# Vision-transformer block: the feed-forward pass works on two groups of four images, and the coupling is made on ScalarE

**Profile.** The page is one execution under the profiler, slowest core; times in us unless marked ns, Lnnn a source line. Parts: engine busy times, 40 slices in busy tenths (PEclk is TensorE's granted clock), DMA queues, the critical chain, the costliest instruction groups (busy, mean ns, idle before and its releaser), DMA issues.

```text
span 4065.1 us, 84521 instructions
## 1 busy us (share of the span) xinstructions
PE 3857.1 (95%) x29966; PEld 2761.4 (68%) x29966; DVE 3042.6 (75%) x7327; ACT 2481.0 (61%) x5890; POOL 1818.8 (45%) x2960
## 2 busy tenths in 40 slices
PE   6999999999999999999999999699999999999998
PEld 5888888888888888888888887444444444444444
DVE  6777777777777777777777777477777767777776
ACT  4777777777777777777777777444444444444443
POOL 3666666666666666666666666300000000000000
PEclk9999999999999999999999999799999999999999
DMA  3444444444444444444444444311112112111211
GB/s 106 127 127 127 122 122 123 126 127 124 125 128 128 123 122 122 124 128 126 126 128 126 122 123 105 83 48 57 48 60 59 50 52 60 56 48 60 60 49 40
DMA packets 199842, 398.21 MB, mean 98 GB/s; under 512 B 28032, under 2 KB 133760, under 8 KB 199424
## 3 DMA queue, kind: packets, MB, share of 16 engines
q1 hardware_dynamic: 199424, 392.81, 36.0%
HBM read 131.80 MB, written 53.26 MB: 46 GB/s over the span
## 4 chain that ended last, share of the span: by engine, by line
PE 81%; DVE 7%; issue 3%; ACT 3%; POOL 3%; DMA 2%; SPq 0%; DVEq 0%; POOLq 0%; ACTq 0%
PE ps L1307 13%; PE ps L1027 13%; PE ps L1316 7%; PE ps L1114 7%; PE ps L1062 6%; PE ps L1075 5%; PE ps L1325 4%; PE ps L1141 4%; PE ps L1321 3%; PE ps L1122 3%; PE ps L1099 3%; DVE mx L855 3%; PE ps L1148 3%; DVE mx L851 2%; PE ps L1143 2%
## 5 line engine op out<-in xcount | busy, mean ns | idle before, releaser
L1027 PE MATMUL ps<-xb,w_tok 128*128 128x196 f32 x3072 | 694.8, 350 | 0.8 <-DVE h L767 0.5
L851 DVE TENSOR_REDUCE mx<-ps 128x4 f32<-128x512 f32 x512 | 352.6, 689 | 362.6 <-PE ps L1143 362.6
L525 POOL TENSOR_SCALAR ve<-mv 128x4 f32<-128x4 f32 x64 | 14.9, 233 | 1286.8 <-DVE mv L911 1286.8
L1307 PE MATMUL ps<-X,cn_w 128*128 128x394 f32 x1536 | 552.6, 502 | 0.0
L855 DVE TENSOR_REDUCE mx<-ps 69x2 f32<-69x396 f32 x1024 | 528.8, 556 | 0.0
L545 ACT ACTIVATE p<-ps 128x394 f32<-128x394 f32 x1024 | 454.9, 499 | 78.1 <-PE ps L1075 68.6
L1027 PEld LDWEIGHTS ps<-xb,w_tok 128*128 128x128 f32 x3072 | 487.0, 190 | 1.2 <-DVE h L767 0.8
L663 ACT ACTIVATE a<-ps,cn_b 128x394 f32<-128x394 f32 x384 | 226.6, 590 | 368.4 <-PE ps L1307 354.8
L496 POOL TENSOR_TENSOR h<-h,att 128x256 f32<-128x256 f32 (+1 forms) x256 | 188.2, 755 | 533.3 <-DVE att L844 533.3
L1307 PEld LDWEIGHTS ps<-X,cn_w 128*128 128x128 f32 x1536 | 280.3, 191 | 176.3 <-issue 3.0
L1148 PE MATMUL ps<-kZ,qT 128*69 128x396 f32 x1024 | 398.4, 455 | 0.1
(11 more groups left out here) (140 smaller groups left out, 8784.9 us busy)
## 6 DMA issues: line engine op xcount, KB each, us to landing
kZ<-kT SPq DMA_DIRECT2D x512, 198.0 KB, 3.6
qZ<-qT SPq DMA_DIRECT2D x256, 396.0 KB, 5.0
xb<-in_x SPq DMA_DIRECT2D x128, 588.0 KB, 6.5
h_scratch<-h SPq DMA_DIRECT2D x128, 128.0 KB
hl<-h_scratch SPq DMA_DIRECT2D x64, 256.0 KB
hk<-h_scratch SPq DMA_DIRECT2D x64, 256.0 KB
out<-hk SPq DMA_DIRECT2D x64, 256.0 KB
h_scratch<-h SPq DMA_DIRECT2D x128, 69.0 KB
```

The costliest lines, as they stand in the source:

```text
L851: v.tensor_reduce(mx[:, 0, 4 * i:4 * i + 4], ps[:, b0, :].rearrange("p (a b) -> p a b", b=P), AX.X, ALU.max, negate=True).then_inc(s_max, 1)
L1027: mm = t_.matmul(ps[:, W[ft], 0:NP], w_tok[:, k, ft * P:ft * P + P], xb[:, par, k, :], start=k == 0, stop=k == KT - 1)
L1307: mm = t_.matmul(ps[:, 4 * c + mt, 0:N2], cn_w1[:, f, mt * P:mt * P + P], X[:, c, state(cyc), f, :], start=f == 0, stop=f == FT - 1)
```

**Starting point.**

| | before |
|---|---|
| time, median of 3 runs | 4073.27 us (4049.71 to 4074.95) |
| profiled execution | 4066.9 us, span 4065.1 us |
| PE busy | 3857.1 us, 95% |
| VectorE (DVE) busy | 3042.6 us, 75% |
| ScalarE (ACT) busy | 2481.0 us, 61% |
| GpSimd (POOL) busy | 1818.8 us, 45% |
| share of PE in the chain that ended last | 81% |

**Reference program.**

```python
h = h + attention(layernorm(h))
x = layernorm(h)                      # per image: 197 tokens x 256 features, float32
gf = global_net(mean over tokens of x)          # one gate per image
for _ in range(3):
    tf = sigmoid(gelu(gelu(gelu(x @ w1 + b1) @ w2 + b2) @ w3 + b3) @ w4 + b4)
    coupling = 0.1 + adaptive_range * (0.7 * gf + 0.3 * tf - 0.5) * 2.0
    x = x + coupling * twist(x)       # [p_r, -p_i, -o_r, o_i] of x = [o_r, o_i, p_r, p_i]
h = h + x
```

**Patch.** Eight images are a round now: four chunks in two groups, G = 0 (chunks 0, 1) and G = 1 (chunks 2, 3), with two PSUM banks for each chunk. A phase makes layers 1 and 2 of one group and layers 3 and 4, the tanh, the coupling and the update of the other. Layer 3 of a group's two chunks goes into rows 0 to 63 and 64 to 127 of one bank, so one GELU covers both; layer 4 reads rows 0 to 63 for one chunk and 64 to 127 for the other, into two banks. The gate's network runs once for the four images of a group. ScalarE makes the coupling `cw` from the tanh with a scale and a bias per image; VectorE's update is two products and two sums (it had eight operations). Loads, statistics and stores are regrouped by four chunks, and two tiles of the first stage give their memory to the second.

```diff
+            sq = sb0("sq", [P, 2, 2, H, HD])
+            qkv = sb0("qkv", [P, 4, 2, 4, H, HD + 1])
...
+        def phases():
+
+            for i in range(QUADS):
+                for cyc in range(CYCLES):
+                    for G in range(2):
+                        oi, ocyc = (i, cyc) if G else (i, cyc - 1) if cyc else (i - 1, CYCLES - 1)
+                        yield i, cyc, G, oi, ocyc
...
+            def gelu3(i, cyc, G):
+                act.wait_ge(l3_done[G], i * CYCLES + cyc + 1)
+                s.activation(a3[:, G, :], ps[:, 4 * G + 1, 0:N2], ACT.Gelu, bias=cn_b3[:, 0:1]).then_inc(a3_ready[G], 1)
+
+            def tanh(i, cyc, c):
+                act.wait_ge(l4_done[c // 2], (i * CYCLES + cyc) * 2 + c % 2 + 1)
+                s.activation(th[:, c, :], ps[:, 4 * (c // 2) + 3 * (c % 2), 0:N2], ACT.Tanh, bias=cn_b4[:, 1:2],
+                             scale=0.5).then_inc(th_ready[c], 1)
+
+            def couple(i, cyc, c):
+                G, e = divmod(c, 2)
+                act.wait_ge(alpha_ready[G], i + 1)
+                act.wait_ge(th_ready[c], i * CYCLES + cyc + 1)
+                for im in range(2):
+                    cols = slice(im * T, im * T + T)
+                    s.activation(cw[:, c, cols], th[:, c, cols], ACT.Identity,
+                                 bias=alpha[:, G, 2 * e + im:2 * e + im + 1], scale=c_tf[:, 0:1])\
+                     .then_inc(cw_ready[G], 1)
+
+            for c in range(4):
...
+            for i, cyc, G, oi, ocyc in phases():
+                O = 1 - G
+                fresh = ocyc == CYCLES - 1 and oi + 1 < QUADS
+                if oi >= 0:
+                    gelu3(oi, ocyc, O)
+                    if fresh:
+                        gnet(oi + 1, O, 1)
+                gelu1(i, cyc, 2 * G)
+                if oi >= 0:
+                    for c in (2 * O, 2 * O + 1):
+                        tanh(oi, ocyc, c)
+                        couple(oi, ocyc, c)
+                    if fresh:
+                        gnet(oi + 1, O, 2)
+                gelu1(i, cyc, 2 * G + 1)
+                if oi >= 0 and ocyc == 1 and oi + 1 < QUADS:
+                    for c in (2 * O, 2 * O + 1):
+                        x_copy(oi + 1, c)
+                gelu2(i, cyc, 2 * G)
+                if cyc == CYCLES - 1 and i + 1 < QUADS:
+                    gnet(i + 1, G, 0)
+                gelu2(i, cyc, 2 * G + 1)
+            gelu3(QUADS - 1, CYCLES - 1, 1)
...
+            def update(i, cyc, c):
 
                 n = i * CYCLES + cyc + 1
+                G, e = divmod(c, 2)
                 old, new = X[:, c, state(cyc)], X[:, c, state(cyc + 1)]
-                dve.wait_ge(alpha_ready[c], i + 1)
-
-                for f, op in ((0, ALU.add), (1, ALU.subtract)):
-                    for im in range(2):
-                        cols = slice(im * T, im * T + T)
-                        v.scalar_tensor_tensor(base[:, c, f, cols], old[:, 1 - f, cols],
-                                               alpha[:, c, im:im + 1], old[:, f, cols], ALU.mult, op)\
-                         .then_inc(base_ready[c], 1)
-                dve.wait_ge(l_ready[c], n * 5)
-                v.scalar_tensor_tensor(u0[:, c, :], old[:, 1, :], c_tf[:, 0:1], th[:, c, :], ALU.mult, ALU.mult)\
-                 .then_inc(u0_ready[c], 1)
-                if cyc == 0 and not first:
+                dve.wait_ge(cw_ready[G], n * 4 - 2 + 2 * e)
+                v.tensor_tensor(u0[:, e, :], old[:, 1, :], cw[:, c, :], ALU.mult).then_inc(u0_ready[G], 1)
+                v.tensor_tensor(u1[:, e, :], old[:, 0, :], cw[:, c, :], ALU.mult).then_inc(u1_ready[G], 1)
+                if cyc == 0 and i:
                     dve.wait_ge(y_done[c], i * 2)
-                dve.wait_ge(base_ready[c], n * 4)
-                dve.wait_ge(u0_ready[c], n)
-                v.tensor_tensor(new[:, 0, :], base[:, c, 0, :], u0[:, c, :], ALU.add).then_inc(x0_new[c], 1)
-                v.scalar_tensor_tensor(u1[:, c, :], old[:, 0, :], c_tf[:, 0:1], th[:, c, :], ALU.mult, ALU.mult)\
-                 .then_inc(u1_ready[c], 1)
-                dve.wait_ge(u1_ready[c], n)
-                v.scalar_tensor_tensor(new[:, 1, :], base[:, c, 1, :], -1.0, u1[:, c, :], ALU.mult, ALU.subtract)\
-                 .then_inc(x1_new[c], 1)
+                dve.wait_ge(u0_ready[G], n * 2 - 1 + e)
+                v.tensor_tensor(new[:, 0, :], old[:, 0, :], u0[:, e, :], ALU.add).then_inc(x0_new[c], 1)
+                dve.wait_ge(u1_ready[G], n * 2 - 1 + e)
+                v.tensor_tensor(new[:, 1, :], old[:, 1, :], u1[:, e, :], ALU.subtract).then_inc(x1_new[c], 1)
...
+            for i, cyc, G, oi, ocyc in phases():
+                O = 1 - G
+                pair = (2 * O, 2 * O + 1)
+                if i + 1 < QUADS:
+                    if cyc == 0:
+                        for c in (2 * G, 2 * G + 1):
+                            stats2(i + 1, c)
+                    elif cyc == 1:
+                        if G == 0:
+                            for c in (0, 1):
+                                apply2(i + 1, c, False)
+                        else:
+                            for c in (2, 3):
+                                apply2(i + 1, c, False)
+                    elif cyc == 2:
+                        for c in (2 * G, 2 * G + 1):
+                            gsums(i + 1, c)
+                if oi >= 0:
+                    for c in pair:
+                        update(oi, ocyc, c)
+                    if ocyc == CYCLES - 1:
+                        if oi + 1 < QUADS:
+                            alphas(oi + 1, O)
+                        for c in pair:
+                            finish(oi, c)
...
+            def layer1(i, cyc, c, f):
+                if cyc:
+                    pe.wait_ge((x0_new, x1_new)[f][c], i * CYCLES + cyc)
+                elif f == 0:
+                    pe.wait_ge(x_ready[c], i * 2 + 2)
+                    if i:
                         pe.wait_ge(y_ready[c], i * 2)
+                if cyc == CYCLES - 1 and f == 0 and i + 1 < QUADS:
+                    pe.wait_ge(x_ready[c], i * 2 + 4)
+                for mt in range(2):
+                    mm = t_.matmul(ps[:, 2 * c + mt, 0:N2], cn_w1[:, f, mt * P:mt * P + P],
+                                   X[:, c, state(cyc), f, :], start=f == 0, stop=f == FT - 1)
+                    if f == FT - 1:
+                        mm.then_inc(l1_done[c // 2], 1)
...
+            def layer2(i, cyc, c):
+                n = i * CYCLES + cyc
+                for f in range(2):
+                    pe.wait_ge(a1_ready[c], n * 2 + f + 1)
+                    mm = t_.matmul(ps[:, 2 * c, 0:N2], cn_w2[:, f, :], a1[:, c, f, :], start=f == 0, stop=f == 1)
+                mm.then_inc(l2_done[c // 2], 1)
+
+            def layer3(i, cyc, G):
+                for e in range(2):
+                    pe.wait_ge(a2_ready[2 * G + e], i * CYCLES + cyc + 1)
+                for e in range(2):
+                    mm = t_.matmul(ps[e * F3:e * F3 + F3, 4 * G + 1, 0:N2], cn_w3[:], a2[:, 2 * G + e, :],
+                                   start=True, stop=True, tile_position=(0, e * F3))
+                mm.then_inc(l3_done[G], 1)
+
+            def layer4(i, cyc, G):
+                pe.wait_ge(a3_ready[G], i * CYCLES + cyc + 1)
+                for e in range(2):
+                    rows = slice(e * F3, e * F3 + F3)
+                    t_.matmul(ps[:, 4 * G + 3 * e, 0:N2], cn_w4r[rows, :], a3[rows, G, :], start=True, stop=True)\
+                      .then_inc(l4_done[G], 1)
...
+            for i, cyc, G, oi, ocyc in phases():
+                O = 1 - G
+                there_ = oi >= 0
+                fresh = ocyc == CYCLES - 1 and oi + 1 < QUADS
+                layer1(i, cyc, 2 * G, 0)
+                if there_:
+                    if fresh:
+                        pe.wait_ge(g_ready[O], oi * 3 + 4)
+                    layer3(oi, ocyc, O)
+                    if fresh:
+                        gnet(oi + 1, O, 1)
+                layer1(i, cyc, 2 * G, 1)
+                if there_:
+                    layer4(oi, ocyc, O)
+                layer1(i, cyc, 2 * G + 1, 0)
+                if there_ and fresh:
+                    gnet(oi + 1, O, 2)
+                layer1(i, cyc, 2 * G + 1, 1)
+                if there_ and ocyc == 1 and oi + 1 < QUADS:
+                    for c in (2 * O, 2 * O + 1):
+                        pe.wait_ge(th_ready[c], oi * CYCLES + ocyc + 1)
+                        x_transpose(oi + 1, c)
+                if there_ and ocyc == CYCLES - 1:
+                    if fresh:
+                        pe.wait_ge(g_ready[O], oi * 3 + 6)
+                    y_transpose(oi, 2 * O)
+                layer2(i, cyc, 2 * G)
+                if there_ and ocyc == CYCLES - 1:
+                    y_transpose(oi, 2 * O + 1)
+                if cyc == CYCLES - 1 and i + 1 < QUADS:
+                    gnet(i + 1, G, 0)
+                layer2(i, cyc, 2 * G + 1)
```

(193 more changed lines are left out.)

120 lines of the change are left out of this document (30 added, 90 removed).

**After the run.** Run time went down by 7.1%.

| | before | after |
|---|---|---|
| time, median | 4069.32 us (4 runs, 4049.71 to 4074.95) | 3775.89 us (4 runs, 3774.13 to 3777.3) |
| ratio | | 0.9287, 95% interval 0.9254 to 0.9319 |
| span of the profiled execution | 4065.1 us | 3772.4 us |

A forecast was written before the change was run, and what follows sets the result against it. The prediction took TensorE to bound the feed-forward stage. Its terms, -150 -65 -30 +30 +15, summed to -200 us, or 3873 us; it predicted 3870 us, range 3790 to 3985.

The forecast's parts named there:

- 45 us of losses: Feed-forward stage: 30 us added for updates queued behind statistics and final sums on VectorE, 15 us for filling a deeper pipeline.
- side-by-side products: Layers 3 and 4: a pair in different array halves takes 1.0 us, saving 1.6 us in each of 96 group-cycles, 150 us.
- That TensorE bounds the stage: Feed-forward stage, some 1,530 us: TensorE is busy 464.87 of 500 us, while VectorE and ScalarE have slack.
- That the work of layers 1 and 2 stays: Feed-forward stage: TensorE's work in layers 1 and 2 is unchanged, so no term in the sum.
- The wait for layer 3's GELU: Layer 4's wait for its GELU, 62.1 us, goes as half of layer 1 lies between: 65 us less for the stage.
- The gate network at half the runs: Feed-forward stage: the gate network runs half as often, which saves about 30 us.
- Removing an update's eight operations adds nothing by itself: Update on VectorE: dropping its eight operations gives no gain of its own, as VectorE doesn't bound.
- The slower case that was named: Updates miss their phase: VectorE's queue late by 4 us in 80 of 96 phases costs 320 us, about 4160 us; chance 0.04.

**Why the prediction was wrong.**

The time was forecast as 3870 us in a range of 3790 to 3985 us, and it is 3776 us: faster, as forecast, by 293 us instead of 200 us, and 14 us below the range. The main cause of the gain is TensorE's own time in the feed-forward pass: layers 3 and 4 of two chunks (of two images each) run side by side in the two halves of the array, in an order in which TensorE hardly waits. With the two chunks put back one behind the other in the same half, all else as changed, the kernel took 3871.77 us, 96 us more. With layer 4 directly behind layer 3 it took 3865.27 us, 89 us more. With the old update in the new order it took 3800.32 us, 24 us more.

Two steps of the forecast failed: it added 45 us of losses where there were none on balance, and it priced the side-by-side products too high. With these two terms at their measured size its sum would have been about 3800 us.

- **That TensorE bounds the stage** was right. The stage went from 1530 to 1237 us, 217 us by less busy time of TensorE and 76 us by less idle time, while ScalarE gained 87 us of work.
- **The losses were the largest miss.** 30 us were added for updates that come late behind statistics and sums, and 15 us for filling the pipeline. TensorE waited 21 us for an update in 32 places, ahead of the transposes of the result. But the old order had that wait too, 28 us in 32 places, and the forecast put it at nothing. The profile names no engine for 31 of these waits of 0.8 us; each ends 0.10 us after the last operation of the update that the transposes need. For the first chunks TensorE waited 22 us where it had waited 19 us. Together that is 4 us less, where 45 us more were forecast.
- **The side-by-side products were mis-sized.** The forecast priced a pair at 1.0 us, from products of the first stage whose price per column was 0.35 to 0.6 of the full one, and took 3.6 us as the price of the four products before. A pair takes 0.81 us in layer 3 and 0.86 us in layer 4. Over the stage layers 3 and 4 went from 346 us (168 and 178) to 174 us: 172 us less, where 150 us were forecast. A pair costs no more than one product did alone. In the same half the second product of layer 3 added 0.66 us, to 1.47 us; side by side it adds nothing.
- **That the work of layers 1 and 2 stays** was right in sum, 8.34 us for two chunks and 8.38 us before, but a price moves within it. A product over the whole array takes 1.52 us for four records behind a visit, that is, behind a stay in layer 3 or 4 in which the array is used in halves, and 1.32 us otherwise. With both layers padded with zeros to the whole array the product behind them took 1.32 us, and the kernel 3826.76 us. Both orders return to the whole array twice for two chunks. In the new one layer 1 pays both times, 5.69 us where it had 5.30 us. In the old one layer 2 of one chunk paid once, 1.52 us, and transposes or the gate network mostly stood behind the other visit. The other chunk's layer 2, 1.56 us in the cycle compared, wasn't behind a visit: it stood directly behind its own layer 1 and waited 0.11 us for the GELU between them; that this wait is all of the extra 0.24 us is not shown. The Trainium skill, in "TensorEngine Tiling (Array Packing)", Key Properties, says that changing the tiling mode drains the engine, and that different tiles can run in parallel. By both rules the traces agree, with 0.2 us for the first, and 0.81 against 1.47 us for a pair for the second.
- **The wait for layer 3's GELU** was priced right, 65 us, and is gone. With layer 4 directly behind layer 3, 64 us of it came back, and 32 us more in other waits, so the order is worth more than this term.
- **The gate network at half the runs** was forecast as 30 us and gave 38 us. A wait of layer 2 for the operation on VectorE that empties its bank, 6 us, was not in the sum and is gone. That makes 285 of the 293 us; the rest isn't placed.
- **"Removing an update's eight operations adds nothing by itself" was wrong in both orders.** In the new order the short update is worth 24 us, at the transposes of the result. In the old order the same update alone made the kernel slower, 4300.43 us against 4059.2 us before. The coupling stands on ScalarE between tanh and the next GELU there, layer 4 waits 1.44 us instead of about 0.7 us for it, and the granted clock falls: 0.88 in the stage against 0.98, with stretches at 0.50, the lower of the two levels, behind such waits. 167 of the 235 us by which that stage grew are longer busy time for the same work, and 68 us are idle time. The forecast looked at VectorE's busy time and not at what the move does to ScalarE's queue.

The slower case that was named, a VectorE queue late by 4 us in 80 of 96 phases (a phase is TensorE's work for two chunks), stayed away even with the old update: VectorE was then busy 444 of 500 us, and TensorE waited 1.3 us for it in each of 30 places, ahead of the transposes.

**What to carry to other kernels.**

Price a pair of half-sized products as one product plus one visit to the divided array, and count the visits: join half-sized products into one visit, and where two can't run side by side, compare padding to the whole array. Moving work from a slack engine to another one is judged by the queue that it lands in, ahead of which operation it stands and who waits for that one, not by either engine's busy share. A change of order and a move of work can need each other: this move costs 6% in the old order and gives 0.6% in the new one. Before a new wait is added to a sum, look whether the old kernel has it already, and where a profile names no engine for an idle time, look in the code for what the instruction waits for and in the timeline for when that ended.

**What was unexpected of the hardware.**

- Two products over the whole array with half their weights zero took 1.32 us for each pair, and the product behind them took no longer than elsewhere. Two in the same half took 1.47 to 1.52 us, and the next product 0.2 us more.
- Waits of 1.44 and 0.69 us, 0.9 us of work apart, were followed by a stretch at a granted clock of 0.50. The kernel before had waits of about 0.7 us in each cycle, and 0.80 us more in some, and its mean granted clock from 3000 to 4000 us was 1.00, though it fell to 0.83 in the stretch from 3305 to 3315 us.
